# VectorE's place for the router's logits: before a weight piece instead of after it

### What is the reference?

```python
x = x + layernorm(attention(layernorm(x)))          # 4 x 256 tokens, 512 wide
x2 = layernorm(x)
g_s, u_s = split(x2 @ shared_w_gate_up.T)           # shared, 512 wide
shared_out = (silu(g_s) * u_s) @ shared_w_down.T
probs = softmax(x2 @ gate_w.T)                      # 16 experts
topk_vals, topk_idx = top_k(probs, 2)
topk_vals = topk_vals / sum(topk_vals)
combine = sum(one_hot(topk_idx) * topk_vals)
g, u = split(einsum('th,eih->eti', x2, w_gate_up))  # 128 wide for each expert
out_e = einsum('eti,ehi->eth', silu(g) * u, w_down)
x = x + layernorm(einsum('eth,te->th', out_e, combine) + shared_out)
```

### What does the change do?

One `cut(1)` goes away from VectorE's program. It stood between the split of the turned activations and `shift_logits`. The later `cut(1)`, between `shift_logits` and `find_top`, stays, and now does the piece that the removed one did. The count of pieces of pair 0 is taken from what is left, and so grows from two to three: two of them (before: one) between `hidden(0)` and `hidden_low(0)`, one between `hidden_low(0)` and `hidden(1)` as before. From there on the order is the same. ScalarE's and TensorE's programs are unchanged.

```diff
                 dve.wait_ge(x1T_done, part + 1)
                 low(xT_hi_done, 4 + part, xT_lo[:, cs, 0:OWN], bank_x1[part], xT_hi[:, cs, 0:OWN], xT_lo_done)
 
-            cut(1)
-
             def shift_logits():
 
                 dve.wait_ge(router_mm, 1)
```

### What does the profiler show before the change?

One profiled execution on the slowest core, in us unless ns is written; L12 is line 12 of the kernel. 1 busy time (PEld: TensorE's weight loads), 2 busy tenths in 40 slices (PEclk: granted clock), 3 DMA queues, 4 the chain that ended last, 5 costly groups with the idle time before them and its releaser, 6 DMA issues.

```text
span 153.7 us, 2638 instructions; the slowest of 8 cores (152.5 to 153.7 us)
## 1 busy us (share of the span) xinstructions
PE 146.1 (95%) x904; PEld 130.2 (85%) x904; DVE 131.5 (86%) x312; ACT 110.6 (72%) x211; POOL 6.9 (4%) x17
## 2 busy tenths in 40 slices
PE   5979999999999999999999999999999999999960
PEld 5979999899989888888888888898788888988960
DVE  1867767787699999999999998889997999999962
ACT  3156779667699989979797984963865779877510
POOL 1300000000000000000000000011430000000010
PEclk9999999999999999999999999999999999999999
DMA  4899999999999989999866727280989999940001
GB/s 141 150 391 346 308 354 328 330 318 356 335 350 320 286 269 322 318 326 350 292 171 173 236 65 262 90 262 11 237 262 273 262 238 329 298 158 0 0 0 68
DMA packets 6636, 36.83 MB, mean 240 GB/s; under 512 B 864, under 2 KB 1248, under 8 KB 3040
## 3 DMA queue, kind: packets, MB, share of 16 engines
q1 hardware_dynamic: 6480, 36.54, 75.7%
q10 hardware_dynamic: 144, 0.13, 0.2%
HBM read 36.41 MB, written 0.26 MB: 239 GB/s over the span
## 4 chain that ended last, share of the span: by engine, by line
PE 61%; issue 25%; DMA 5%; DVE 3%; POOL 2%; ACT 1%; SPq 1%; POOLq 0%; DVEq 0%
PE psX L410 7%; DMA raw<-w_lat 5%; PE psW L360 5%; PE psW L364 5%; PE psW L361 5%; PE psS L507 5%; PE psQ L364 2%; PE psQ L360 2%; PE psQ L361 2%; PE psS L506 2%; PE psQ L410 2%; PE psO L542 2%; PE psO L537 2%; PE psO L538 2%; DVE cut_lo L700 1%
## 5 line engine op out<-in xcount | busy, mean ns | idle before, releaser
L700 DVE TENSOR_TENSOR cut_lo<-raw,cut_hi 128x1024 fp32r<-128x1024 f32 (+2 forms) x64 | 72.3, 1153 | 3.6 <-ACT cut_hi L943 3.3
L943 ACT ACTIVATE cut_hi<-raw 128x1024 fp32r<-128x1024 f32 (+2 forms) x64 | 61.3, 1001 | 4.6 <-PE psW L364 3.0
L1010 ACT ACTIVATE probs<-probs,nmax 128x128 f32<-128x128 f32 (+1 forms) x32 | 14.1, 447 | 0.6 <-DVE nmax L765 0.6
L360 PE MATMUL psS<-cut_hi,xT_hi 128*128 128x512 f32 x36 | 14.2, 394 | 0.0
L364 PE MATMUL psS<-cut_hi,xT_lo 128*128 128x512 f32 x36 | 14.1, 392 | 0.0
L361 PE MATMUL psS<-cut_lo,xT_hi 128*128 128x512 f32 x36 | 14.1, 392 | 0.0
L360 PE MATMUL psW<-cut_hi,o_hi 128*128 128x512 f32 x32 | 13.1, 409 | 0.0
L361 PE MATMUL psW<-cut_lo,o_hi 128*128 128x512 f32 x32 | 12.5, 392 | 0.0
L410 PE MATMUL psX<-xT_own,raw 128*128 128x128 f32 x96 | 11.2, 275 | 0.0
L410 PEld LDWEIGHTS psX<-xT_own,raw 128*128 128x128 f32 x96 | 11.0, 192 | 0.1
L761 DVE CUSTOM_DVE_ANT_0 probs<-psS,mask 128x128 f32<-128x128 f32 (+1 forms) x32 | 9.8, 353 | 0.3 <-issue 0.3
(11 more groups left out here) (199 smaller groups left out, 339.7 us busy)
## 6 DMA issues: line engine op xcount, KB each, us to landing
raw<-w_gu SPq DMA_DIRECT2D x10, 1024.0 KB, 7.5
raw<-w_q SPq DMA_DIRECT2D x8, 1024.0 KB, 15.1
raw<-w_o SPq DMA_DIRECT2D x8, 1024.0 KB, 11.9
raw<-w_dn SPq DMA_DIRECT2D x10, 512.0 KB, 5.1
raw<-w_lat SPq DMA_DIRECT2D x2, 512.0 KB, 8.1
raw<-w_k SPq DMA_DIRECT2D x1, 1024.0 KB, 13.5
raw<-w_v SPq DMA_DIRECT2D x1, 1024.0 KB, 17.1
x_own<-x SPq DMA_DIRECT2D x1, 256.0 KB, 2.9
```

The lines of the kernel that those rows point to most:

```text
L360: nc.tensor.matmul(dst, hi_l, hi_r, start=start and n == 0, stop=False)
L700: nc.vector.tensor_tensor(cut_piece(cut_lo, piece), raw_piece(piece), fp(cut_piece(cut_hi, piece)), ALU.subtract).then_inc(cut_done, 1)
L943: return nc.scalar.activation(dst, src, ACT.Copy)
L1010: nc.scalar.activation(p, p, ACT.Exp, bias=nmax[:, i:i + 1], accum_out=rsum[:, i:i + 1]).then_inc(exp_done, 1)
```

### How long did it take before?

| what | value |
|---|---|
| time, median of 3 runs | 155.83 us (155.82 to 155.85) |
| the profiled execution: its time | 155.52 us |
| its span on the slowest core | 153.7 us (152.5 to 153.7 over the cores) |
| granted clock of TensorE, by core | 0.995 to 1.000 |
| PE (TensorE) busy | 146.1 us, 95% |
| DVE (VectorE) busy | 131.5 us, 86% |
| ACT (ScalarE) busy | 110.6 us, 72% |
| L700, VectorE's pieces | 64 pieces, 72.3 us, mean 1153 ns |

### Faster or slower?

Change in run time: +0.49%.

The kernel before takes 155.85 us (median of 5 executions), the changed kernel 156.77 us (median of 4; 156.82 us over all 5). The ratio is 1.0049 with a 95% interval of 1.0025 to 1.0073, so the change costs 0.4 to 1.1 us.

The account below looks back on a forecast made before the run. TensorE was taken to set the pace in the feed-forward part, so its early stops are paid in full. The sum was 155.83 + 0.9 = 156.7 us, pair 0's 0.2 us only lengthening TensorE's wait; range 156.35 to 157.0 us.

Parts of the forecast that it names:

- The logits are not ready when the removed piece would have started: Ahead of the shift: logits run 105.30 to 106.26 us, so VectorE without the piece waits from 105.41, 0.9 us.
- The shift and the product of pair 0 gain 0.2 us: Pair 0: product starts at about 109.3 instead of 109.56 us; its transpose, about 0.2 us behind the matmuls, wins that.
- The transpose of pair 1 has no slack: Pair 1: product moves 0.9 us, 112.56 to 113.45; the transpose, 0.1 us behind its end, moves from 113.14 to about 114.05.
- Nothing behind gives it back: Behind pair 1: TensorE is busy 10.00 of 10 us, VectorE 8.74, so the 0.9 us is paid in full.
- The strongest way to the other side: TensorE's next waits covered by hidden slack, leaving only pair 0's 0.2 us: 155.6 us; chance within 0.2% 0.07.
- Late splits or late transfer slots: Experiments' rival: late gate-and-up 2 piece or raw-weight slots hold TensorE or transfers; moved piece 156.8 us or above; no chance given.
- VectorE's total of work: Experiment's rival: from pair 1 on each added VectorE microsecond counts, so filler at pair 2 gives 156.6 us; no chance given.

### Why was the prediction right?

For each pair VectorE writes a product, which TensorE transposes; between the products VectorE splits pieces of weights, 1.13 us each from start to start. The main cause of the loss is one weight piece more between VectorE's products of pairs 0 and 1, where TensorE has only 0.05 us of slack. The transpose of pair 1 on TensorE comes 4.13 us behind that of pair 0 instead of 3.04 us, on every core to 0.01 us, and the trace shows a stop of 0.92 us ahead of it (0.92 to 0.93 us on the 8 cores). With one piece moved behind the product of pair 1 and the change otherwise kept, the step was 3.04 us again and the kernel took 155.47 us against 155.78 us before the change.

- The logits are not ready when the removed piece would have started, so VectorE idles for about 0.9 us. Right: it waited 0.89 us for TensorE's logits. This idle time is harmless in itself; with the piece moved it was still there (0.87 us) and nothing was lost. It costs because the piece that used to fill it now stands in front of something that TensorE waits for.
- The shift and the product of pair 0 gain 0.2 us. Right: the transpose of pair 0 came 4.63 us behind the start of the logits instead of 4.80 us, 0.17 us. One reading behind it was loose. The forecast put that transpose, before the change, 0.2 us behind the end of the matmuls ahead of it. The end that the trace gives for the last of them, 109.64 + 0.39 = 110.03 us, is only 0.07 us ahead of the transpose at 110.10 us. What fits is the starts: the transpose came 0.46 us behind the start of that matmul, and these matmuls stand 0.23 us apart.
- The transpose of pair 1 has no slack, 0.1 us at most, and its product moves by 0.9 us. Right: measured from the logits, that product starts 8.23 us behind instead of 7.26 us and the transpose 8.76 us instead of 7.84 us, 0.97 and 0.92 us more, which leaves 0.05 us of slack. And with 0.79 us of filler put into the kernel before ahead of that product, the transpose moved by 0.77 us, and the kernel took 156.6 us (ratio 1.0072, 1.0049 to 1.0095).
- Nothing behind gives it back. Right: from the start of the logits to the end of TensorE's last matmul the mean of the 8 cores rose by 0.92 us (43.28 to 44.20 us), and the time by 0.92 us in the medians (155.85 to 156.77 us; ratio 1.0049, 1.0025 to 1.0073). The sum of the three measured steps is -0.17 + 1.09 + 0.04 = 0.96 us where 0.9 us was forecast. The forecast left out the last 0.04 us, by which the step behind the stopped transpose is longer (4.45 us instead of 4.41 us); it appears in each kernel that had the stop and in none without.
- The strongest way to the other side was slack hidden by the modelled ends of TensorE's matmuls, so that only the gain would stay. It fell with the filler run: 0.79 us more ahead of the product of pair 1 moved the transpose by 0.77 us.
- The other rivals fell too. Late splits or late transfer slots are not the cause: with a piece pulled forward in the kernel before, so that no weight was split late ahead of the stop, the step was the same 4.13 us, and with one piece moved behind the product of pair 1 the pieces behind the logits stayed late and the loss was gone. VectorE's total of work is not either: the filler of the same length two pairs later left the time where it was (ratio 1.0010, 0.9986 to 1.0034), as it fell into a wait of 0.69 us.

What stays open is whether the version with the early shift and the moved piece is faster than the kernel before: its trace shows 0.18 us less from the logits to the transpose of pair 2 and 0.26 us less to the end of the last matmul (43.02 against 43.28 us, means of the 8 cores), and the interval of its time (0.9916 to 1.0015) holds 1.

### What carries over to other kernels?

An instruction that seems to delay a small chain may be standing in dead time; before moving it, read when the operand of what follows lands, and follow the moved work to the next place where the engine that sets the pace waits for it. Microseconds of an engine that is not the bottleneck have a price by place: 0.8 us on VectorE cost 0.8 us ahead of one product and nothing two pairs later. To bring the chain forward without loss, the filler work had to be moved behind the next product with no slack as well, and not only behind the chain.

### What did the runs show of the hardware?

The same program reaches the same instruction at quite different times: the logits start between 104.97 and 106.24 us on the eight cores of one execution of the changed kernel, and between 104.78 and 105.45 us in the kernel before, with the distances from there to the transposes of the first three pairs equal to 0.02 us. That spread is as large as the effect, and it arises ahead of the change: on core 1 the first direct queries start at 15.35 us before and at 16.48 us after, and the logits are 1.22 us apart. The end varies as well: from the last matmul to the end of the span that core took 5.15 us before and 4.54 us after. The span of one core would have given a wrong size; distances between instructions near the change gave it to a few hundredths of a microsecond.

A stop of TensorE named in the trace is shorter than the true delay of the starts (0.60 us against 0.77 us with the filler, 0.92 us against 1.09 us in the changed kernel), as the matmul ahead of the stop is shown as 0.39 to 0.40 us long where the starts of such matmuls stand 0.23 us apart. The start times are what to subtract.
